# Contraction rows of attention by way of DRAM, with another order of the two passes and another share of PSUM

**Trace summary.** How to read it: one execution, slowest core, us unless ns; L and a number is a source line. 1 busy time by engine, 2 the same in 40 slices (tenths; PEclk the granted TensorE clock), 3 DMA queues, 4 the chain that set the end, 5 groups by cost and what they waited for, 6 DMA issues and landing times.

```text
span 818.8 us, 10087 instructions
## 1 busy us (share of the span) xinstructions
PE 747.5 (91%) x4048; PEld 556.0 (68%) x4048; DVE 336.7 (41%) x540; ACT 204.5 (25%) x298; POOL 236.6 (29%) x210
## 2 busy tenths in 40 slices
PE   3999999999999899828888798869999999999998
PEld 3788888888888788414434364434888888888886
DVE  6422211322255888824666446562632211132111
ACT  4422100121111111104545425556322120012200
POOL 5475520265462111000011000120345541055500
PEclk9999999999999999757999899998999999999999
DMA  6122200032123005740544553310012210012011
GB/s 237 39 86 71 90 26 1 0 103 65 60 70 129 1 13 73 105 67 2 81 73 70 85 80 47 43 37 32 0 39 78 78 64 14 1 65 64 14 42 61
DMA packets 16766, 47.18 MB, mean 58 GB/s; under 512 B 3600, under 2 KB 4112, under 8 KB 14992
## 3 DMA queue, kind: packets, MB, share of 16 engines
q1 hardware_dynamic: 16720, 46.54, 24.2%
HBM read 31.59 MB, written 2.75 MB: 42 GB/s over the span
## 4 chain that ended last, share of the span: by engine, by line
PE 76%; SPq 9%; DMA 6%; ACT 4%; issue 2%; POOL 1%; DVE 1%; ACTq 0%
PE ps L919 21%; PE ps L921 21%; PE ps L920 21%; SPq L366 5%; DMA q_rows<-max_rows 5%; PE ps L1175 3%; ACT probs L585 3%; SPq L381 2%; PE ps L1152 2%; PE ps L1113 2%; PE ps L1139 2%; PE ps L936 1%; PE ps L1098 1%; DMA x<-x_in 1%; PE ps L1105 1%
## 5 line engine op out<-in xcount | busy, mean ns | idle before, releaser
L919 PE MATMUL ps<-xt_hi,gu_hi 128*128 128x512 f32 x448 | 175.4, 392 | 0.2 <-issue 0.2
L921 PE MATMUL ps<-xt_lo,gu_hi 128*128 128x512 f32 x448 | 174.4, 389 | 0.0
L920 PE MATMUL ps<-xt_hi,gu_lo 128*128 128x512 f32 x448 | 174.3, 389 | 0.0
L752 DVE TENSOR_TENSOR act_f<-ps,silu_g 128x512 f32<-128x512 f32 x56 | 38.8, 692 | 223.6 <-PE ps L921 134.1
L465 POOL TENSOR_TENSOR act_lo<-act_f,act_hi 128x512 fp32r<-128x512 f32 x56 | 72.2, 1290 | 193.0 <-ACT act_hi L543 192.9
L457 POOL TENSOR_TENSOR gu_lo<-raw,gu_hi 128x1024 fp32r<-128x1024 f32 x28 | 70.0, 2501 | 143.9 <-ACT gu_hi L517 105.8
L585 ACT ACTIVATE probs<-ps 128x1024 f32<-128x1024 f32 x80 | 81.8, 1023 | 107.7 <-PE ps L1152 107.7
L533 ACT ACTIVATE silu_g<-ps 128x512 f32<-128x512 f32 x56 | 33.5, 599 | 298.9 <-PE ps L921 298.9
L919 PEld LDWEIGHTS ps<-xt_hi,gu_hi 128*128 128x128 f32 x448 | 84.1, 188 | 18.0 <-issue 1.1
L921 PEld LDWEIGHTS ps<-xt_lo,gu_hi 128*128 128x128 f32 x448 | 84.1, 188 | 17.5
L920 PEld LDWEIGHTS ps<-xt_hi,gu_lo 128*128 128x128 f32 x448 | 84.1, 188 | 17.2
(11 more groups left out here) (96 smaller groups left out, 908.2 us busy)
## 6 DMA issues: line engine op xcount, KB each, us to landing
raw<-w_gu SPq DMA_DIRECT2D x28, 512.0 KB, 3.2
raw<-w_down SPq DMA_DIRECT2D x28, 256.0 KB, 2.7
q_rows<-qt_hi SPq DMA_DIRECT2D x32, 128.0 KB
k_rows<-kt_hi SPq DMA_DIRECT2D x32, 128.0 KB
raw<-w_qkv SPq DMA_DIRECT2D x6, 512.0 KB, 3.2
x<-x_in SPq DMA_DIRECT2D x8, 256.0 KB, 7.4
q_rows<-qt_lo SPq DMA_DIRECT2D x16, 128.0 KB
k_rows<-kt_lo SPq DMA_DIRECT2D x16, 128.0 KB
```

Source lines behind the costliest of these rows:

```text
L752: nc.vector.tensor_tensor(act_fs[f][:, n % 2, :], ps[:, 2 + n % 2, :], silu_gs[f][:, n % 2, :], ALU.mult).then_inc(act_f_ready, 1)
L919: nc.tensor.matmul(dst, w[0], v[0], start=first, stop=False)
L920: nc.tensor.matmul(dst, w[1], v[0], start=False, stop=False)
L921: return nc.tensor.matmul(dst, w[0], v[1], start=False, stop=last)
```

**Timings so far.**

| what | before |
|---|---|
| time, median of 3 runs (lowest to highest) | 819.38 us (818.47 to 820.82) |
| profiled execution: own time, span | 820.55 us, 818.8 us |
| granted TensorE clock, mean of the span | 0.962 |
| busy share of the span: TensorE, VectorE, ScalarE | 91%, 41%, 25% |
| TensorE's waits for the exponential at L1113, 325 to 550 us | 21.3 us in 42 waits, longest 1.1 |
| output projection of the first sequence in the chain of waits | 475.72 to about 488.5 us |
| last exponential of attention in the chain of waits | 559.55 us |
| DMA from 325 to 550 us | 13.44 MB, 40.7% of 16 engines |
| first gather of rows on the queue after the last projection of q, k, v | 332.04 us |

**Task.**

```python
x = x + 0.5 * ffn(layernorm(x))              # x: (2, 512, 512) float32, inner width 1792
x = x + attention(layernorm(x))
x = x + 0.5 * ffn(layernorm(x))

def attention(h):                            # 32 heads of 16
    q, k, v = split(clip(h @ w_qkv.T, -8, 8))
    q, k = layer_norm(q) * qw + qb, layer_norm(k) * kw + kb
    scores = q @ k.T / 4 + slope[head] * (key - query)      # masked where key > query
    return softmax(scores) @ v @ w_out.T

def ffn(h):
    h = h * rsqrt(mean(h * h)) * ln_w
    return (silu(h @ gate.T) * (h @ up.T)) @ down.T
```

**Patch.** q and k keep the order of their dimensions. Each part of each is stored whole to DRAM (`store_rows`, six stores of 1 MB for each sequence), beside the slope rows, copied there at the start (four copies of 1 MB). A load is then two DMAs of 1 MB with all 128 rows, where it was 16; the maxima of a group go by one DMA, where there were four. The second sequence is stored in slots 1, 3 and 5, the third load moves into slot 2, and later loads keep their slots. The first pass has one pair of banks, the second two by turns. In a unit, the second pass's mask goes ahead of the first pass's, and two of the products with v come a unit or more earlier or later.

```diff
-HALF = 64
+HALF = 4 * HD
+MAX_ROWS = (3, 35)
+        row_store = [nc.dram_tensor(f"{n}_row_store", [B, P, PARTS + 1, KC * S], F32, kind="Internal").ap() for n in "qk"]
-        EXPB, PV, TB = 4, 6, 7
+        EXPB, PV, TB = 2, 6, 7
         def unit_bank(m):
-            return 2 * (m % 2)
+            return 0
+        def exp_bank(idx):
+            return EXPB + 2 * (idx % 2)
+            def store_rows(b, which):
+                sp.wait_ge(qk_lo_ready, TILES * (b + 1))
+                for j, part in which:
+                    low = part == (1, 2)[j]
+                    source = (qkt_lo if low else qkt_hi)[b][j]
+                    sp.dma_start(row_store[j][b, :, part, :],
+                                 source.bitcast(F32).rearrange("p c n -> p (c n)")).then_inc(rows_stored[b], 16)
             def load_rows(e):
-                sp.wait_ge(qk_lo_ready, TILES * (b + 1))
+                sp.wait_ge(rows_stored[b], 16 * 2 * PARTS)
+                sp.wait_ge(con_copied, 16 * 2 * B)
...
+                for tiles, store in ((q_rows, row_store[0]), (k_rows, row_store[1])):
+                    sp.dma_start(tiles[slot].bitcast(F32).rearrange("p c n -> p (c n)"),
+                                 store[b, 32 * d:32 * d + 32].rearrange("m r n -> (m r) n")).then_inc(rows_loaded[slot], 16)
             def load_max(G):
+                sp.dma_start(q_rows[(G // 2) % RING][MAX_ROWS[0]:P:32, 2 * (G % 2):2 * (G % 2) + 2, :].bitcast(F32),
+                             max_rows[:, G % 2, :]).then_inc(max_loaded[G % 2], 16)
...
-            sp.dma_start(con_q_rows, con_q).then_inc(con_copied, 16)
-            sp.dma_start(con_k_rows, con_k).then_inc(con_copied, 16)
+            for b in range(B):
+                for j, con in enumerate((con_q, con_k)):
+                    sp.dma_start(row_store[j][b, :, PARTS, :], con).then_inc(con_copied, 16)
...
-            for e in range(RING):
-                load_rows(e)
+            store_rows(0, by_use)
+            load_rows(0)
+            load_rows(1)
             for s in range(1, NG + 1):
                 load_max(s - 1)
-                if s >= 4 and s % 2 == 0 and s // 2 + 1 < LOADS:
+                if s < 6 and s % 2:
+                    store_rows(1, by_use[s - 1:s + 1])
+                if s % 2 == 0 and s // 2 + 1 < LOADS:
                     load_rows(s // 2 + 1)
...
             def unit_bank_free(m):
-                if m >= 2:
-                    kind, i, j = unit_at[m - 2]
+                if m >= 1:
+                    kind, i, j = unit_at[m - 1]
             def mask_b(G, n):
-                    pe.wait_ge(exp_done, idx)
-                mask_banks(EXPB, EXP_DIAGONAL[n], mask, ident_bf)
+                    pe.wait_ge(exp_done, idx - 1)
+                mask_banks(exp_bank(idx), EXP_DIAGONAL[n], mask, ident_bf)
...
-                    if s < NG:
-                        mask_a(s, i)
                     if 0 <= s - 2 < NG:
                         mask_b(s - 2, i)
                     if s < NG:
+                        mask_a(s, i)
                         pass_a(s, i)
                     if 0 <= s - 2 < NG:
                         pass_b(s - 2, i)
                     if i == 0 and 0 <= s - 3 < NG:
-                        probs_v(s - 3, (2, 3))
-                    if i == 1 and 0 <= s - 3 < NG:
                         probs_v(s - 3, (4,))
-                    if i == 3 and 0 <= s - 2 < NG:
+                    if i == 2 and 0 <= s - 2 < NG:
                         probs_v(s - 2, (0, 1))
+                    if i == 4 and 0 <= s - 2 < NG:
+                        probs_v(s - 2, (2, 3))
```

More of the change, by code:

```diff
@@ L48 @@
 PARTS = 3
-SCORE_ROWS = PARTS * HD + 4
-SHIFTED_ROWS = SCORE_ROWS + 2
-HALF = 64
+HALF = 4 * HD
+MAX_ROWS = (3, 35)
 MAX_UNITS = [[(3, 0, 0)], [(3, 1, 0)], [(2, 0, 0), (0, 0, 384)], [(2, 1, 0), (0, 1, 384)], [(1, 0, 0), (1, 1, 256)]]
@@ L223, in build @@
         max_rows = place("max_rows", [32, 2, P], F32, 131 * KB)
-        con_q_rows = nc.dram_tensor("con_q_rows", con_q.shape, F32, kind="Internal").ap()
-        con_k_rows = nc.dram_tensor("con_k_rows", con_k.shape, F32, kind="Internal").ap()
+        row_store = [nc.dram_tensor(f"{n}_row_store", [B, P, PARTS + 1, KC * S], F32, kind="Internal").ap() for n in "qk"]
         ps = persistent.enter_context(nc.psum_tensor("ps", [P, 8, 512], F32))
-        EXPB, PV, TB = 4, 6, 7
+        EXPB, PV, TB = 2, 6, 7
         x_loaded = [sem(f"x_loaded{t}") for t in range(TILES)]
@@ L266, in build @@
         vones_ready = sem("vones_ready")
+        rows_stored = [sem(f"rows_stored{b}") for b in range(B)]
         rows_loaded = [sem(f"rows_loaded{n}") for n in range(RING)]
@@ L310, in unit_bank, with rows @@
         def unit_bank(m):
-            return 2 * (m % 2)
+            return 0
+        def exp_bank(idx):
+            return EXPB + 2 * (idx % 2)
         def projection_bank(b, t):
-            return unit_bank(unit_no["Y", b, t]) if b == 0 else 4 + t % 2
-        def rows(tiles, G, j, s, count):
-            return tiles[(G // 2) % RING][HALF * s:HALF * s + count, 2 * (G % 2) + j, :]
+            return t % 2 if b == 0 else 4 + t % 2
+        def rows(tiles, G, j, s):
+            return tiles[(G // 2) % RING][HALF * s:HALF * s + HALF, 2 * (G % 2) + j, :]
         def piece_source(p):
@@ L352, in load_rows @@
             def load_rows(e):
                 b, d, slot = e // 4, e % 4, e % RING
-                sp.wait_ge(qk_lo_ready, TILES * (b + 1))
-                if e == 0:
-                    sp.wait_ge(con_copied, 16 * 2)
-                elif e < RING:
+                sp.wait_ge(rows_stored[b], 16 * 2 * PARTS)
+                sp.wait_ge(con_copied, 16 * 2 * B)
+                if 1 <= e < RING:
                     sp.wait_ge(qkv_done, 3 * TILES)
-                else:
+                elif e >= RING:
@@ L399, in _ @@
                 load_piece(piece_no[p])
-            for e in range(RING):
-                load_rows(e)
+            by_use = [(j, part) for part in range(PARTS) for j in range(2)]
+            store_rows(0, by_use)
+            load_rows(0)
+            load_rows(1)
             for s in range(1, NG + 1):
                 load_max(s - 1)
-                if s >= 4 and s % 2 == 0 and s // 2 + 1 < LOADS:
+                if s < 6 and s % 2:
+                    store_rows(1, by_use[s - 1:s + 1])
+                if s % 2 == 0 and s // 2 + 1 < LOADS:
                     load_rows(s // 2 + 1)
@@ L584, in exp @@
                     act.wait_ge(pv_step, idx - PROBS + 1)
-                nc.scalar.activation(probs[:, idx % PROBS, :, :], ps[:, EXPB:EXPB + 2, :],
+                nc.scalar.activation(probs[:, idx % PROBS, :, :], ps[:, exp_bank(idx):exp_bank(idx) + 2, :],
                                      ACT.Exp).then_inc(exp_done, 1)
@@ L591, in take_max_rows @@
                 if G >= 2:
-                    act.wait_ge(max_loaded[G % 2], 16 * 4 * (G // 2))
+                    act.wait_ge(max_loaded[G % 2], 16 * (G // 2))
                 nc.scalar.activation(max_rows[:, G % 2, :], ps[0:32, TB, 0:P], ACT.Copy).then_inc(max_taken, 1)
@@ L614, in _ @@
                 for i in range(NU):
-                    if i == 1 and 0 <= s - 1 < NG:
+                    if i == 1 and 0 <= s - 3 < NG:
+                        take_output(s - 3)
+                    if i == 2 and 0 <= s - 1 < NG:
                         take_max_rows(s - 1)
@@ L618, in _ @@
                         exp(s - 2, i)
-                    if i == 1 and 0 <= s - 3 < NG:
-                        take_output(s - 3)
                     if (s, i) in NEXT_HIGH_AT:
@@ L883, in _ @@
                     if (s, i) in WO_HIGH_AT:
+                        dve.wait_ge(rows_stored[0], 16 * 2 * PARTS)
                         split_high(WO_PIECES[WO_HIGH_AT[s, i]])
@@ L1073, in unit_bank_free @@
                         pe.wait_ge(x_updated, FFN_UPDATES + QT * i + j + 1)
-                elif m == 0:
+                else:
                     pe.wait_ge(q_var_ready, 2 * (TILES - 1))
-                else:
-                    pe.wait_ge(qkv_clipped, TILES - 1)
-                    pe.wait_ge(q_var_ready, 2 * TILES - 1)
             def attn_turn(b, t):
@@ L1123, in mask_b @@
                 idx = NU * G + n
-                if idx == 0:
+                if idx < 2:
                     pe.wait_ge(q_var_ready, 2 * TILES)
@@ L1134, in pass_a @@
                     e = G // 2
-                    pe.wait_ge(rows_loaded[e % RING], 16 * 16 * (e // RING + 1))
+                    pe.wait_ge(rows_loaded[e % RING], 16 * 2 * (e // RING + 1))
                 for qt, j, col in MAX_UNITS[n]:
@@ L1139, in pass_a @@
                         last = nc.tensor.matmul(ps[:, unit_bank(m) + s, col:col + width],
-                                                rows(q_rows, G, j, s, SCORE_ROWS)[:, qt * P:(qt + 1) * P],
-                                                rows(k_rows, G, j, s, SCORE_ROWS)[:, 0:width],
```

(32 more changed lines are left out.)

**Effect.** Run time went down by 0.62%.

The kernel after takes 814.93 us (median of 6, 814.06 to 815.92) against 819.87 us before (median of 6, 818.47 to 822.48); the ratio is 0.9938, 95% interval 0.9919 to 0.9957. It is faster by 5 us, less than half of the 11.5 us that were forecast. The profiled execution took 814.32 us with a span of 812.5 us, 6.3 us under the span before.

What follows compares the result with a forecast made beforehand. Attention was held bound by a 13.6 us initial TensorE stall behind row gathers, then by the exponential loop plus short waits for rows and maxima. Gains of 8 + 2 + 1.5, about 11.5 us, gave 808 us, range 797 to 822 us.

Steps and rivals of the forecast that it cites:

- The step that failed: Output projection, inside the second-pass trace from group 0 to 12: about 13 us subtracted to get 12.1 us a slot.
- the first slots would eat most of the stall's gain: Attention start: first pass alone on one pair takes two slots of 11 to 13 us, eating most of 13.6 us.
- the rows would come 5 us late: Before attention: 6 MB store and 2 MB load take about 32 us at 250 GB/s, so rows come some 5 us late.
- The way to a slower kernel: Stores near 118 GB/s: 6 MB takes 51 us, attention starts 25 us late, end near 830 us; slower 0.15.
- a slot would fall from 12.1 us to 11.2 to 11.5 us: Later attention slots: freed of the exponential loop and gathers' issue time, each saves 0.7 us, over 12 slots some 8 us.
- the last two slots would gain 2 us: End of attention: the last two slots, which have no first pass, gain about 2 us more.
- 4 MB of copies at the start do no harm: Kernel beginning: the 4 MB of copies should fit ahead of the weights' need.

**Why the prediction missed.**

The main cause of the outcome: the change is a large gain and a large loss in one. With the contraction rows by way of DRAM alone, the old shares of PSUM and the old order of a unit kept, the kernel took 793.6 us, 26.5 us under the 820.1 us of the kernel before beside it. The new shares and the new order on top of that bring it to 814.9 us, so they cost 21.4 us: 14.2 us of it come before the second pass starts, some 8 us lie in the two output projections, and the rest nearly cancels. Put into the kernel before alone, they gave 836.8 us, 16.8 us over; the two halves do not simply add. The 5 us of the whole change are what is left.

**The step that failed** is the output projection. The forecast took it as about 13 us when it worked out the slot of the kernel before, and gave it no term in its sum, as if the change left it alone. The same edit that gave the first pass one pair made a projected tile wait for the tile just before it, though the two lie in different banks. VectorE's addition to x then stands between the tiles, 1.18 us each time; the first projection adds 18.8 us where it added 13.2 us, and the second waits for another 2.3 us. With the wait set two tiles back and nothing else changed, the kernel takes 807.8 us, 7.1 us less. By the profiles, the terms are 2.3 us gained at the start, 8.9 us in the slots and 3.0 us in the last stretch, less 5.6 and 2.3 us in the projections: 6.3 us, the difference of the spans (818.8 and 812.5 us). That the kernel with this repair lands on the forecast of 808 us is in part luck, since the other terms come to 14.2 us where 11.5 were forecast, and the largest of them for another reason than the one given.

**That the first slots would eat most of the stall's gain** was right. The 13.6 us for which TensorE stood before its first maxima came are gone, but with one pair the first pass and the maxima take turns, 2.73 us a unit for the units with two reductions, and the two slots last 26.3 us, where 11 to 13 us each were forecast. The second pass starts 2.3 us earlier than before, within the 0 to 4 us that were forecast. That is luck in part: the parts named, 13.6 us less about 9 for the slots and 5 for late rows, come to about nothing, and the rows were not late. With two pairs in these two slots alone they take 15.2 us, and the kernel 802.3 us.

**That the rows would come 5 us late**, with 6 MB stored and 2 MB loaded at 250 GB/s, was wrong on the careful side. The six stores were issued from 304.9 us, the loads could follow at 323.1 us, 18.2 us later, at 415 GB/s in the middle, and TensorE waited for no row; the first pass starts at 335.1 us, 0.4 us later than before. The way to a slower kernel, stores at the gathers' 118 GB/s, did not come about. One difference is that a store of a whole tile touches all 128 partitions, while a gather of one part wrote 16. The Trainium skill's page "SBUF — State Buffer", section "Door 1: The DMA port swizzle", says that the rate hangs on how many of SBUF's 16 ports the partitions of a transfer reach, and lists, as limits, about 109 GB/s for partitions 0 to 15 and 436 GB/s for all 128. The two rates here fit that order, at 118 and 415 GB/s, but with the DMA engines full the gathers moved 129 to 138 GB/s, above the page's 109; no run here shows the ports themselves, or tries another reason, such as that the gathers stay within SBUF.

**That a slot would fall from 12.1 us to 11.2 to 11.5 us** was right as a number: 11.23 us in nearly every slot, and 8.9 us over the twelve slots (136.4 against 145.3 us without the projection), where 8 were forecast. The reason given was wrong. It said that the loop of exponential, mask and products through the single exponential pair paced the slot and that the second pair would free it. But 12.1 us was a mean. With that loop in place, slots of the kernel before in which nothing came late took 10.9 us; the first, at a granted clock of 0.55, took 15.3 us, and those in which gathered rows and the maxima behind them came late took up to 14.2 us. With the old shares of PSUM and only the rows changed, the slot is 10.91 us with 23.2 us of waits for the exponential still there, and the twelve slots are 10.6 us shorter than before. So the gain came from the rows, and the undisturbed slot became 0.3 us longer. The likely reason is the loop through the first pass's single pair; the new order of a unit came with it and was not tried by itself. The Trainium skill's page "Perfetto Trace Analysis", section "Matmuls", asks for groups of products to rotate through PSUM banks so that emptying one overlaps the next; the 37.2 us of waits for row maxima, where before there were 1.4 us, agree with it.

**That the last two slots would gain 2 us** was nearly right: from the second pass of group 12 to the end it is 295.2 us after and 295.9 us before, and the 2.3 us of the second projection lie in it; without them this stretch gains 3.0 us. **That 4 MB of copies at the start do no harm** held: the DMA share of the first 20 us went from 0.66 to 0.89, and TensorE was busy for 20.0 of the next 20 us against 19.5 us.

**What to carry to other kernels.**

A bank rule has more users than the loop for which it is changed: before taking a stage as constant, look up every wait that reads the edited expression. Taking a pair of PSUM banks from one pass to give it to another is paid first where only the first pass runs, at the fill of a pipeline, and a pair can be lent there until the other pass starts. A mean pitch is not the pace of one loop: before a slot is put down to a loop whose waits are visible, read the slots one by one, and take those in which nothing else came late.

**What the runs showed of the hardware.**

Here a round trip through DRAM beat a gather within SBUF, 793.6 against 820.1 us, with the maxima's four DMAs made one in the same edit. Six whole tiles were stored and the two row tiles of the first load brought back between 304.9 us and the first pass at 335.1 us, hidden behind the projections to q, k and v. In all, 32 MB moved between 295 and 560 us at 30.4% of the DMA engines; with the gathers it was 13.4 MB between 325 and 550 us at 40.7%. That is about 81 and 92 us of all 16 engines.

The granted clock fell to 0.50, the 1.2 GHz level, between about 335 and 345 us in every kernel run here, after TensorE had waited in turn with VectorE; there a pair of 512-column products took 0.79 us where it takes 0.50 us at 2.4 GHz. It came back to 1.00 by about 370 us in the kernel after and by about 360 us with the rows alone, where the second pass starts earlier.
